# The last two layers of a recommendation tower: samples on partitions and a row operation in place of matmuls

### What does this kernel compute?

```python
x = layer_norm(dense_t @ Wd.T, gd, bd)
y = layer_norm(jnp.einsum('bnd,ed->bne', sparse_t, Ws), gs, bs)
y = jnp.einsum('bne,pn->bep', y, Wsi)
y = layer_norm(y, gsi, bsi)
T = jnp.concatenate([x[:, None, :], jnp.swapaxes(y, 1, 2)], axis=1)
Z = jnp.einsum('bnd,bmd->bnm', T, T)
z = layer_norm(Z[:, TRIL_I, TRIL_J] @ Wl.T, gl, bl) * mask      # 384 of 512 columns
h = jnp.concatenate([z, r_dense_t], axis=1)
h = jnp.maximum(h @ W_top1 + b_top1, 0.0)    # 512
h = jnp.maximum(h @ W_top2 + b_top2, 0.0)    # 256
y = h @ W_top3                               # 1
```

### Which lines change?

Layer 2 takes `h1_t` as the stationary operand and the weights as the moving one, so that the 128 samples of a tile lie on partitions and the 256 columns in the free dimension; its bias enters through a product with a row of ones. Layer 3 is one operation of VectorE that takes the maximum with 0, multiplies with the weights (on every partition, in `top`) and sums the row. ScalarE's `relu2` and `copy_y` and TensorE's `layer3` are gone. Each tile's 128 results leave by their own transfer from a column of `y`, and the host orders the samples so that no reordering is left in the kernel.

```diff
@@ build
         h1_t = sb("h1_t", [P, H1 // P, P])
-        h2_t = sb("h2_t", [P, H2 // P, P])
-        y_row = sb("y_row", [1, BATCH])
+        top = sb("top", [P, 2, H2])
+        h2_w = sb("h2_w", [P, H2])
+        y = sb("y", [P, TILES])
...
@@ block.sync
             sp.dma_start(w2[:], w2_t.rearrange("(k p) o -> p k o", p=P)).then_inc(s_w12, 16)
 
-            sp.wait_ge(s_y, TILES)
-            sp.dma_start(out, y_row[:]).then_inc(s_out, 16)
-            sp.wait_ge(s_out, 16)
+            sp.dma_start(top[:], top_rep).then_inc(s_top, 16)
+
+            for t in range(TILES):
+                sp.wait_ge(s_y, t + 1)
+                sp.dma_start(out[:, t * P:(t + 1) * P].rearrange("o p -> p o"), y[:, t:t + 1]).then_inc(s_out, 16)
+            sp.wait_ge(s_out, 16 * TILES)
...
@@ block.tensor
             def layer2(t):
+                if t == 0:
+                    pe.wait_ge(s_top, 16)
                 pe.wait_ge(*reader["wide_ps"])
-                reader["wide_ps"] = (s_h2, t + 1)
+                reader["wide_ps"] = (s_y, t + 1)
+                pe.matmul(wide_ps[:, 0:H2], ones[0:1, :], top[0:1, 0, :], start=True, stop=False)
                 for k in range(H1 // P):
                     pe.wait_ge(s_h1, 2 * t + k // 2 + 1)
-                    for m in range(H2 // P):
-                        last = pe.matmul(wide_ps[:, m * P:(m + 1) * P], w2[:, k, m * P:(m + 1) * P], h1_t[:, k, :],
-                                         start=(k == 0 and m == 0), stop=(k == H1 // P - 1), skip_group_check=True)
+                    last = pe.matmul(wide_ps[:, 0:H2], h1_t[:, k, :], w2[:, k, :], start=False, stop=(k == H1 // P - 1))
                 last.then_inc(s_h2_ps, 1)
-
-            def layer3(t):
-                pe.wait_ge(s_h2, t + 1)
-                pe.wait_ge(*reader["wide_ps"])
-                reader["wide_ps"] = (s_y, t + 1)
-                for k in range(H2 // P):
-                    last = pe.matmul(wide_ps[0:1, 2 * P:3 * P], v("w3", k), h2_t[:, k, :],
-                                     start=(k == 0), stop=(k == H2 // P - 1))
-                last.then_inc(s_y_ps, 1)
...
                     turn_feats(t, 0)
-                for t in tiles(s - 12):
-                    layer3(t)
                 for t in tiles(s - 9):
...
@@ block.scalar
-            def relu2(t):
-                act.wait_ge(s_h2_ps, t + 1)
-                if t:
-                    act.wait_ge(s_y_ps, t)
-                for m in range(H2 // P):
-                    last = act.activation(h2_t[:, m, :], wide_ps[:, m * P:(m + 1) * P], ACT.Relu, bias=v("b2", m))
-                last.then_inc(s_h2, 1)
-
-            def copy_y(t):
-
-                act.wait_ge(s_y_ps, t + 1)
-                src = wide_ps[0:1, 2 * P:3 * P].rearrange("o (h q j b) -> o h j q b", h=2, q=2, j=BLOCKS)
-                dst = y_row[0:1, t * P:(t + 1) * P].rearrange("o (h j q b) -> o h j q b", h=2, q=2, j=BLOCKS)
-                for h in range(2):
-                    last = act.copy(dst[:, h], src[:, h])
-                last.then_inc(s_y, 1)
...
                     copy_feats(t, 0)
-                for t in tiles(s - 11):
-                    copy_y(t)
                 for t in tiles(s - 10):
                     relu1(t)
...
-                for t in tiles(s - 10):
-                    relu2(t)
                 for g in blocks(s - 1):
                     squares(g, 0)
...
@@ block.vector
+            def outputs(t):
+                dve.wait_ge(s_h2_ps, t + 1)
+                if t == 0:
+                    dve.wait_ge(s_top, 16)
+                if t:
+                    dve.wait_ge(s_y, t)
+                dve.scalar_tensor_tensor(h2_w[:], wide_ps[:, 0:H2], 0.0, top[:, 1, :], ALU.max, ALU.mult,
+                                         accum_out=y[:, t:t + 1]).then_inc(s_y, 1)
...
                     row_products(g)
+                for t in tiles(s - 12):
+                    outputs(t)
...
@@ layout (host)
-    a["ids"] = get["ids"].reshape(n, P).T
+    order = np.arange(BATCH).reshape(TILES, HALVES, 2, BLOCKS, 8).transpose(0, 1, 3, 2, 4).reshape(BATCH)
+
+    a["ids"] = get["ids"][order].reshape(n, P).T
...
-    a["dense"] = get["r_dense_t"].reshape(TILES, 2, BLOCKS, 2, 8, DENSE).transpose(0, 1, 3, 2, 4, 5)\
-        .reshape(TILES, P, DENSE)
+    a["dense"] = get["r_dense_t"].reshape(TILES, P, DENSE)
...
+    a["top_rep"] = np.tile(np.stack([get["b_top2"], get["W_top3"].reshape(H2)]), (P, 1, 1))
```

More of the change, by code:

```diff
@@ L84, in columns @@
     return out, at
-VEC, VECS = columns([("gs", 1), ("gd", 1), ("bd", 1), ("gl", ZK), ("bl", ZK), ("b1", H1 // P), ("b2", H2 // P),
-                     ("w3", H2 // P), ("gi", 5), ("bi", 5), ("gj", 5), ("bj", 5)])
+VEC, VECS = columns([("gs", 1), ("gd", 1), ("bd", 1), ("gl", ZK), ("bl", ZK), ("b1", H1 // P), ("gi", 5), ("bi", 5), ("gj", 5), ("bj", 5)])
 CON, CONS = columns([("ident", P), ("centre", P), ("pick_i", 5 * PROJ), ("pick_j", 5 * PROJ), ("is_x", CHUNKS),
@@ L91, with build @@
                      ("low_v", 1)])
-def build(nc, table, ids, offsets, dense, consts, vecs, bs_rep, wd_t, ws2, wsi_rep, wl_t, w1_t, w2_t, out):
+def build(nc, table, ids, offsets, dense, consts, vecs, bs_rep, wd_t, ws2, wsi_rep, wl_t, w1_t, w2_t, top_rep, out):
     with ExitStack() as ctx:
@@ L218, in build @@
             "s_z_t"))
-        s_h1_ps, s_h1, s_h2_ps, s_h2, s_y_ps, s_y = map(sem, ("s_h1_ps", "s_h1", "s_h2_ps", "s_h2", "s_y_ps", "s_y"))
+        s_top, s_h1_ps, s_h1, s_h2_ps, s_y = map(sem, ("s_top", "s_h1_ps", "s_h1", "s_h2_ps", "s_y"))
         def c(name):
@@ L1054, in layout @@
     for name, src, w in (("gs", "L0_rec_gs", 1), ("gd", "L0_rec_gd", 1), ("bd", "L0_rec_bd", 1),
-                         ("gl", "L0_rec_gl", ZK), ("bl", "L0_rec_bl", ZK), ("b1", "b_top1", H1 // P),
-                         ("b2", "b_top2", H2 // P), ("w3", "W_top3", H2 // P)):
+                         ("gl", "L0_rec_gl", ZK), ("bl", "L0_rec_bl", ZK), ("b1", "b_top1", H1 // P)):
         vec[:, VEC[name][0]:VEC[name][1]] = get[src].reshape(-1, P)[:w].T
@@ L1062, in layout @@
     a["w2_t"] = get["W_top2"]
+    a["top_rep"] = np.tile(np.stack([get["b_top2"], get["W_top3"].reshape(H2)]), (P, 1, 1))
     return a
-_INS = ["table", "ids", "offsets", "dense", "consts", "vecs", "bs_rep", "wd_t", "ws2", "wsi_rep", "wl_t", "w1_t", "w2_t"]
+_INS = ["table", "ids", "offsets", "dense", "consts", "vecs", "bs_rep", "wd_t", "ws2", "wsi_rep", "wl_t", "w1_t", "w2_t", "top_rep"]
 def kernel(**inputs):
```

### What does the profiler show before the change?

The page is one execution under the profiler, slowest core; times in us unless marked ns, Lnnn a source line. Parts: engine busy times, 40 slices in busy tenths (PEclk is TensorE's granted clock), DMA queues, the critical chain, the costliest instruction groups (busy, mean ns, idle before and its releaser), DMA issues.

```text
span 187.5 us, 4431 instructions
## 1 busy us (share of the span) xinstructions
PE 144.4 (77%) x1693; PEld 108.3 (58%) x1693; DVE 128.1 (68%) x295; ACT 108.8 (58%) x256; POOL 103.4 (55%) x114
## 2 busy tenths in 40 slices
PE   0499969938197498749999399999849987778774
PEld 0285746626185387518697296869738653764273
DVE  0387964699539957997899767989976789720210
ACT  3223368275348745767796649779773976543321
POOL 4777977777777777877777777777720000000000
PEclk9999996987669958999999889999996999999999
DMA  4992011731111111111111111111100000000000
GB/s 100 268 367 48 13 24 28 226 108 28 25 29 28 28 28 24 32 25 29 28 28 28 25 33 28 30 22 32 30 18 0 3 0 2 3 3 0 0 0 0
DMA packets 8694, 8.30 MB, mean 44 GB/s; under 512 B 3937, under 2 KB 5729, under 8 KB 8674
## 3 DMA queue, kind: packets, MB, share of 16 engines
q0 software_dynamic: 3328, 3.41, 9.4%
q1 hardware_dynamic: 5346, 4.62, 8.0%
HBM read 8.02 MB, written 0.00 MB: 43 GB/s over the span
## 4 chain that ended last, share of the span: by engine, by line
POOL 53%; issue 19%; PE 14%; ACT 6%; DVE 4%; DMA 2%; POOLq 1%; SPq 0%; ACTq 0%; DVEq 0%
POOL emb L285 53%; PE bank L484 4%; PE bank L448 4%; PE bank L474 2%; DMA emb<-in_table,idx 1%; ACT spr L601 1%; DMA ids_off<-in_offsets 1%; DVE var_p L908 1%; PE bank L493 1%; ACT sq L635 1%; PE bank L419 1%; DVE z_stats L944 1%; PE bank L389 1%; ACT z_t L677 1%; POOLq L95 1%
## 5 line engine op out<-in xcount | busy, mean ns | idle before, releaser
L285 POOL DMA_INDIRECT emb<-in_table,idx x104 | 102.2, 983 | 33.4 <-issue 31.4
L601 ACT CAST spr<-bank 64x1024 fp32r<-64x1024 f32 x32 | 32.2, 1006 | 10.5 <-PE bank L389 10.0
L363 PE MATMUL bank<-con,emb 128*128 128x128 f32 x52 | 10.6, 324 | 24.2 <-DMA emb<-in_table,idx 23.9
L900 DVE TENSOR_TENSOR spr<-bank,spr 64x512 fp32r<-64x512 f32 x32 | 22.0, 688 | 8.1 <-ACT spr L601 7.5
L363 PEld LDWEIGHTS bank<-con,emb 128*128 128x128 f32 x52 | 6.4, 157 | 32.0 <-DMA emb<-in_table,idx 31.0
L389 PE MATMUL bank<-spread,emb_n 128*128 128x192 f32 (+4 forms) x128 | 22.8, 326 | 0.5 <-DVE emb_n L890 0.5
L908 DVE TENSOR_REDUCE var_p<-sq 128x16 f32<-128x512 f32 x32 | 21.8, 680 | 1.3 <-ACT sq L635 0.8
L927 DVE TENSOR_TENSOR terms<-bank,rstd_p 128x512 f32<-128x512 f32 x32 | 21.8, 686 | 0.5
L389 PEld LDWEIGHTS bank<-spread,emb_n 128*128 128x128 f32 x128 | 21.3, 210 | 1.3 <-DVE emb_n L890 0.8
L635 ACT ACTIVATE sq<-bank 128x512 f32<-128x512 f32 x32 | 19.3, 604 | 2.0 <-PE bank L406 1.6
L448 PE MATMUL bank<-wl,feats_t 128*128 128x512 f32 x40 | 19.1, 597 | 1.1 <-ACT feats_t L668 0.6
(11 more groups left out here) (111 smaller groups left out, 203.8 us busy)
## 6 DMA issues: line engine op xcount, KB each, us to landing
emb<-in_table,idx POOLq DMA_INDIRECT x104, 2.4
wl<-in_wl_t SPq DMA_DIRECT2D x1, 1280.0 KB, 8.7
w<-in_w_t SPq DMA_DIRECT2D x2, 512.0 KB, 6.4
w<-in_w_t SPq DMA_DIRECT2D x1, 768.0 KB, 5.6
dense_sb<-in_dense SPq DMA_DIRECT2D x1, 512.0 KB, 4.5
wsi_raw<-in_wsi_rep SPq DMA_DIRECT2D x1, 208.0 KB, 3.2
con<-in_consts SPq DMA_DIRECT2D x1, 207.5 KB, 2.7
con<-in_consts SPq DMA_DIRECT2D x1, 128.0 KB, 2.5
```

Of the source, the lines that this page charges most:

```text
L285: pool.indirect_dma_start(emb[:, t, i, h * D:(h + 1) * D], None, table, bass.IndirectOffsetOnAxis(ap=idx[:, at:at + 1], axis=0),).then_inc ...
L601: act.copy(spr[a, g % 2, h, :, :], spread_ps[a, :].unsqueeze(1).to_broadcast([D, 2, COLS]))\
L900: dve.tensor_tensor(spr[b, g % 2, h, 0, :], spread_ps[a, :], spr[a, g % 2, h, 0, :].bitcast(F32), ALU.subtract).then_inc(s_spr, 1)
```

### What were the times without the change?

| what | value |
|---|---|
| time, median of 3 runs | 191.01 us |
| the three runs | 191.46, 189.69, 191.01 us |
| span of the profiled execution, first to last instruction | 187.5 us |
| own time of the profiled execution | not listed apart from the three runs |
| granted TensorE clock, mean of the span | 0.927 |
| last indirect gather issued | about 136 us |

### What happened to the run time?

Slower: a run takes 5.8% more time than it did.

| | before | after |
|---|---|---|
| time, median | 190.44 us (189.69 to 191.46, 4 runs) | 200.89 us (199.68 to 203.41, 4 runs) |
| ratio | | 1.058, 95% interval 1.052 to 1.064: slower |
| profiled execution | span 187.5 us | 200.5 us, span 198.7 us |
| issue of the last transfer | 185.97 us | 190.83 us |
| from there to the end of the span | 1.5 us | 7.9 us |

The account below looks back on a forecast made before the run. POOL's gathers were taken to set the pace until about 136 us, so only the tail behind them could move the end. Terms -1.3 - 1.0 + 0.2 + 0.6 = -1.5 us gave 189.5 us for 191.01, range 187.7 to 191.3.

Parts of the forecast that it names:

- The gathers are not touched, and the first three transfers lie ahead of the tail, so they can't move the end.: POOL's gathers set the pace until about 136 us, untouched by the change; only the tail behind the last gather counts.
- The last store costs 0.6 us more.: End of kernel: 128 pieces of 4 bytes from 128 partitions replace one row; 0.6 us added, old store about 1.3.
- The strongest way to the other side: Slower end: 4-byte pieces cost some 3 us, VectorE operation holds the bank longer; 192.5 us; slower by over 1% 0.07.
- The last tile saves 1.3 us.: Last tile: layer 2 2.2 us for 2.0, bias product mostly hidden, VectorE 0.45; transfer issued near 184.7, 1.3 us earlier.
- Tile 2 saves 1.0 us.: Tile 2: wide products wait until 168.83 for the bank; layer 2 ends near 167.1, copy near 167.7, 1.0 us earlier.
- Tile 1 costs 0.2 us.: Tile 1: half-clock layer 2 costs 0.4 to 0.8 us more, layer 3 saves 0.6, copying 0.3; net 0.2 slower.
- The forecast for the layers alone: Tail terms without the store: last tile -1.3 us, tile 2 -1.0 us, tile 1 +0.2 us.

### Why was the prediction wrong?

The main cause of the measured loss is that each tile's results leave as 128 pieces of 4 bytes that lie side by side in memory. Such a store takes over 6 us to be confirmed (the last one was waited for 7.1 us, the old store of one row 0.8 us), and while one was under way a gather took 8.13 us in place of 2.5 and an instruction load of 16 KB 3.4 us in place of about 1. With the results turned into four rows and stored at once, and layers 2 and 3 as in the change, the kernel took 190.17 us, a ratio of 1.005 (1.000 to 1.010) to the kernel before; with the small pieces the ratio is 1.058 (1.052 to 1.064).

The 11.2 us by which the span grew (187.5 to 198.7) divide, by the profiled executions, into four parts:

| part | us | read from |
|---|---|---|
| the last store, from its issue to the end | +6.3 | 7.87 for 1.53 |
| tile 0's store among the gathers | +3.8 | with that store held, the last result came at 187.03 in place of 190.80 |
| stores behind the last gather, ahead of the last one | +2.6 | with tile 0's store held until tile 1 was done, and with rows in place of all small pieces, the last result came at 187.03 and at 184.40 |
| the new layers 2 and 3 | -1.5 | last result 0.1 before a store can be issued: 184.5 for 185.97 |

Each part comes from one execution of each kernel, and executions of the kernel with rows took from 188.47 to 191.23 us. The first two costs are above such a spread. The third is about as large; it rests on the stage in which it arises, layer 1 of tile 2, which took 4.54 us in both kernels that have a store ahead of it there, and 2.92 in the others. The last row can't be told from nothing, as the profiled execution with rows was the fastest of ten.

Point by point:

- *The gathers are not touched, and the first three transfers lie ahead of the tail, so they can't move the end.* This is the step that failed first: the stores ahead of the last were put at nothing, and they cost 3.8 and 2.6 us. The gathers' transfers are not independent of them. Tile 0's store went out at 112.54, a gather issued at 114.01 landed 8.13 us later, and TensorE started block 12 at 122.19 in place of 116.31. A store of the same kind put into the kernel before, with its layers untouched, made it start at 121.05 (ratio 1.007, 1.002 to 1.012, as later blocks caught up). Stores of the same 512 bytes as rows from one partition, at the same place, left it at 116.43 and the time unchanged (ratio 0.994, 0.987 to 1.001). What delays a gather by over 5 us in the middle is not ahead of the tail: TensorE had been waiting for the gathers there before the change too (0.55 us, at 116.30), less than 25 us of gathers were left to catch up in, and TensorE still started block 15, the last one, 4.1 us late (142.90 for 138.76).
- *The last store costs 0.6 us more.* This term was mis-sized tenfold: 6.3 us. It was read from a load of 52 KB that lands in 1.8 us. A load into 128 partitions says nothing about a store to memory in pieces this small and this close: with nothing else running the store of 128 neighbouring pieces was waited for 6.2 us, the same pieces 512 bytes apart 1.1 us, and one row of 512 bytes 0.8 us.
- *The strongest way to the other side was pieces that cost 3 us.* The kind was right and the size half; that such a store also delays other transfers was not in it. Its other condition, that the VectorE operation holds the bank longer than layer 3 did, did not come: in the kernel that stores rows the wide products behind it start 0.6 us earlier.
- *The last tile saves 1.3 us.* It saves 0.94 up to the issue of its store: 3.93 us from the start of the sum to the store's issue, for 4.87. The product that adds the bias (0.6 us) could not start ahead of the second half of the sum, and the layer behind it takes 1.99 us, as much as before.
- *Tile 2 saves 1.0 us.* In the kernel that stores rows the wide products start at 168.21 in place of 168.83: 0.6 us. Layer 2 with its bias takes 2.6 us there in place of 2.05, where 2.2 had been put.
- *Tile 1 costs 0.2 us.* The forecast names 0.4 to 0.8 us more for layer 2 and 0.9 less for layer 3 and the copy, which is a gain; only with the 0.45 us of the VectorE operation, not named there, does it come to about 0.2 slower. With the results stored as rows, the statistics of tile 2 begin at 155.77 in place of 155.67: 0.1 later. With small pieces something else happened here. Behind tile 1's store at 150.54 an instruction load of 16 KB took 3.4 us, ScalarE was 1.2 us late, and layer 1 of tile 2 ran at a granted clock of 0.63, in 4.54 us for 2.92. With all four stores moved to the end of the kernel the load, the copy and the layer took what they took before, and the last result came 2.2 us earlier than with only tile 0's store held, at 184.88 in place of 187.03. So the stores are shown to be the cause; that it works through the instruction load is read from the trace.

The forecast for the layers alone, -1.3 - 1.0 + 0.2 = -2.1 us, is not borne out by the times either. Stage by stage the profiled executions show 0.94 us saved in the last tile and 0.6 in tile 2, about 1.5 us. But the kernel that stores rows, which gives 0.67 us of that back, took a ratio of 1.005 (1.000 to 1.010): no gain is shown, and where the rest goes is open.

The Trainium skill, "DMA: Bandwidth & Descriptors", section "Specifications", gives 512 bytes as the least transfer for full rate and says that the engines read, modify and write below that. The trace agrees that small pieces can be slow, but the boundary does not show in these waits, which are of single stores and say nothing of a rate: pieces of 64 bytes side by side were waited for 1.1 us, no more than pieces of 512 bytes (1.2 us). Only 4, 8 and, a little, 16 bytes side by side were slow (6.2, 2.8 and 1.4 us). The same page of the Trainium skill says, in section "Anatomy of one DMA — SWDGE (gpsimd) path", that the completion is signalled only when the last byte is confirmed in the target memory. The stores here went through another queue, and the trace is in line with it for them: for 6.6 us the transfer engines were busy for a share of 0.01, and the wait went on. It does not show what the time went into.

### What carries over to other kernels?

Cost a small store by the size and closeness of its pieces, not by its bytes: a column with one value on each partition, written to neighbouring words, is a different thing from a row of the same bytes, and the nearest row of a profile to price it by is a store, never a load. Four columns turned into rows by one product and one copy took 0.67 us here and saved over 6 at the end alone. And a transfer that no one waits for is not free: look at which gathers, loads and instruction loads run beside it, and how much slack their readers have.

### What did the runs show of the hardware?

- A store of 128 pieces of 4 bytes, side by side in memory, was waited for 6.0 to 6.7 us with nothing beside it, in the result's tensor and in a scratch tensor alike; 32 pieces 3.6 us; 128 pieces of 8 bytes 2.8 us and of 16 bytes 1.4 us. The same 4-byte pieces 16, 64 or 512 bytes apart took 1.1 us.
- Four such stores to four neighbouring stretches of 512 bytes, issued behind each other, were all confirmed within 9.2 us of the first issue, 7.1 us of waiting behind the last: they don't add up.
- Among gathers such a store landed after 8.4 us itself (in the kernel before, with one put in). In the changed kernel one gather after it took 8.13 us in place of 2.5, and the busy share of the transfer engines rose from 0.14 to 0.48 while they moved less, 22 GB/s for 27; the gathers' own packets took 45.8% of the engines' time for 13.2%, those of the store 0.7%.
- Behind such a store an instruction load of 16 KB took 3.4 us and 2.8 us, where it took 1.0 us with all stores at the end.
- One such store put among the gathers of the kernel before cost only a ratio of 1.007 (1.002 to 1.012), though it held block 12 for 4.7 us: where later work can catch up, a stall costs less than its length.
